# The second layer's attention: q and k laid out per head through memory, 128-wide projection tiles, 64-column heads

**Trace summary.** How to read it: one execution, slowest core, us unless ns; L and a number is a source line. 1 busy time by engine, 2 the same in 40 slices (tenths; PEclk the granted TensorE clock), 3 DMA queues, 4 the chain that set the end, 5 groups by cost and what they waited for, 6 DMA issues and landing times. The chain is left out here.

```text
span 1024.1 us, 19407 instructions
## 1 busy us (share of the span) xinstructions
PE 889.1 (87%) x6454; PEld 793.4 (77%) x6454; DVE 669.2 (65%) x1717; ACT 442.6 (43%) x903; POOL 222.2 (22%) x234
## 2 busy tenths in 40 slices
PE   3469887799999958899999999946999799999994
PEld 2346555799999956788889888735878699999994
DVE  2447665766666555477878787745666577887771
ACT  2346655433333325555664566412201245555551
POOL 4511110200000020213222312311000134444542
PEclk9668889799999978899999999985689899999998
DMA  3983550000000000000000000003400256666751
GB/s 97 281 194 98 111 125 15 2 1 1 2 0 0 1 0 1 2 1 1 2 1 1 0 0 1 2 0 80 135 17 24 93 179 203 201 215 225 227 168 15
DMA packets 28373, 69.67 MB, mean 68 GB/s; under 512 B 7962, under 2 KB 20026, under 8 KB 25914
## 3 DMA queue, kind: packets, MB, share of 16 engines
q1 hardware_dynamic: 21402, 60.77, 19.6%
q0 software_dynamic: 6912, 8.13, 4.0%
HBM read 57.75 MB, written 11.14 MB: 67 GB/s over the span
## 5 line engine op out<-in xcount | busy, mean ns | idle before, releaser
L637 DVE SCALAR_TENSOR_TENSOR ta_sq<-ta_sq,causal 128x512 f32<-128x512 f32 x96 | 66.6, 707 | 51.2 <-ACT ta_sq L546 49.5
L183 POOL TENSOR_TENSOR rstd<-vareps,neg_half 128x2 f32<-128x2 f32 x32 | 23.3, 728 | 322.3 <-DVE vareps L161 322.2
L546 ACT ACTIVATE ta_sq<-bank 128x512 f32<-128x512 f32 x96 | 56.3, 599 | 64.8 <-PE bank L440 64.5
L2017 POOL DMA_INDIRECT out<-ec_y,ec_ids x32 | 54.3, 1697 | 93.0 <-ACT ec_y L2269 88.1
L1000 DVE SCALAR_TENSOR_TENSOR h<-bank,re_comb,h 128x192 f32<-128x192 f32 (+1 forms) x128 | 47.5, 413 | 40.7 <-PE bank L823 39.2
L2169 PE MATMUL bank<-ec_wd,ec_act_e 128*128 128x192 f32 x384 | 70.2, 326 | 0.0
L440 PE MATMUL bank<-ta_qs,ta_ks 96*128 96x256 bf16 x192 | 40.2, 309 | 33.0 <-DMA ta_ks<-qk_parts 28.6
L2448 DVE TENSOR_TENSOR ec_wgu_low<-ec_wgu,ec_wgu_high 128x512 fp32r<-128x512 f32 x96 | 66.3, 694 | 2.8
L879 ACT ACTIVATE re_relu<-bank 128x512 f32<-128x512 f32 x56 | 33.4, 596 | 78.3 <-PE bank L785 78.1
L2156 PE MATMUL bank<-ec_xgt_high,ec_wgu_high 128*128 128x256 f32 x192 | 60.4, 315 | 2.4 <-DVE ec_xgt_high L2454 2.4
L2169 PEld LDWEIGHTS bank<-ec_wd,ec_act_e 128*128 128x128 f32 x384 | 61.8, 190 | 0.0
(11 more groups left out here) (273 smaller groups left out, 2741.5 us busy)
## 6 DMA issues: line engine op xcount, KB each, us to landing
ec_wgu<-in_wgu SPq DMA_DIRECT2D x16, 1536.0 KB, 7.7
ec_wd<-in_wd SPq DMA_DIRECT2D x16, 576.0 KB, 3.7
qk_parts<-ta_parts SPq DMA_DIRECT2D x8, 576.0 KB, 3.0
ta_ks<-qk_parts SPq DMA_DIRECT2D x48, 96.0 KB, 4.5
ta_qs<-qk_parts SPq DMA_DIRECT2D x8, 288.0 KB, 3.8
w<-in_w SPq DMA_DIRECT2D x1, 1792.0 KB, 7.7
w<-in_w SPq DMA_DIRECT2D x1, 1728.0 KB, 11.7
ta_qs<-qk_parts SPq DMA_DIRECT2D x8, 192.0 KB, 4.2
```

Source lines behind the costliest of these rows:

```text
L546: act.activation(sq[:, (AJ * s + hd) % NSQ, :, :], pscore[hd % 2][:, :].rearrange("p (t n) -> p t n", t=TT), ACT.Square, bias=1.0, scale=0 ...
L637: dve.scalar_tensor_tensor(out=one, in0=one, scalar=1.0, in1=m.causal[:, :, :], op0=ALU.add, op1=ALU.mult).then_inc(weighted, 1)
L2017: pool.indirect_dma_start(out[:, :], bass.IndirectOffsetOnAxis(ap=ids[:, s, t:t + 1], axis=0), y[:, s, t, :], None, compute_op=ALU.add).th ...
```

**Starting point.**

| what | value |
|---|---|
| time, median of 3 runs | 1020.95 us (1020.79 to 1023.0) |
| the profiled execution: its time | 1025.92 us |
| its span | 1024.1 us |
| PE busy, of the span | 889.1 us (87%) |
| DVE busy | 669.2 us (65%) |
| ACT busy | 442.6 us (43%) |
| POOL busy | 222.2 us (22%) |
| mean granted TensorE clock | 0.914 |
| DMA `qk_parts<-ta_parts` (first layer), 576 KB | 3.0 us from issue to landing |
| DMA `ta_qs<-qk_parts` (first layer), 288 KB | 3.8 us from issue to landing |

**Reference program.**

```python
xz = x @ W_up                                   # 192 -> 2 * 288
x_mlstm, z = jnp.split(xz, 2, axis=-1)
x_conv = silu(causal_conv(x_mlstm, conv_w, conv_b))   # 4 taps along the tokens
q = x_conv @ Wq; k = x_conv @ Wk; v = x_mlstm @ Wv
ig = concat(q, k, v) @ Wi + bi
fg = concat(q, k, v) @ Wf + bf
log_D = cumsum(log_sigmoid(fg))[:, None] - cumsum(log_sigmoid(fg))[None] + ig   # lower triangle
D = exp(log_D - max(log_D))
C = (q_head @ (k_head / sqrt(36)).T) * D
normalizer = maximum(abs(C.sum(-1)), exp(-max_log_D)) + 1e-6
h = (C / normalizer) @ v_head
h = headwise_layernorm(h) * norm_w
out = ((h + skip * x_conv) * silu(z)) @ W_down
```

**Change tried.**

- q and k are projected in 5 tiles of 128 columns. The two gates' weights for q and k are folded into a spare range of q/k tile 2, those for v into the mixed up tile, so the separate gate projection is gone.
- Each q/k tile is split into a high and a low part, stored to `head_parts` in memory, and loaded back per head: three 36-row parts stacked on 108 rows, (high, high, low) for q and (high, low, high) for k. A head's scores are then fp32r matmuls over 108 rows; the mask on GpSimd is gone.
- The up projection has 5 tiles of 128 columns, and the 64 channels beyond the first 128 hold high and low parts stacked: 5 matmuls a tile instead of 6, and 7 a tile for q/k instead of 9.
- v comes straight from x with W_up @ Wv made once at the start, in fp32r, with a column of sums (for the mean) beside each head's 36.
- Each head has 64 columns of values, two heads (a pair) side by side in PSUM; `attend` works on pairs, on 4 `ct` buffers.
- In the head norm, the square moves to ScalarE, the mean comes from the extra column, and the product with `zact` moves to GpSimd.

```diff
+                scratch = a["head_parts"]
+                flat = lambda x: x.bitcast(F32)
+
+                def place(b, s):
+                    if not isinstance(b, int) or b > 0:
+                        sp.wait_ge(qk_loaded[1 - s], (b + s) * (LOADS // 2))
+                        pass_gate(sp, m)
+                    for part, tile, ready in ((0, qk_high, qk_raised), (1, qk_low, qk_split)):
+                        for i, (k, rows_, first) in enumerate(((slice(2, 3), 2 * REST, 2 * P), (slice(0, 2), P, 0),
+                                                               (slice(3, 5), P, 2 * P + 2 * REST))):
+                            sp.wait_ge(ready, 3 * b + i + 1)
+                            n = rows_ * (k.stop - k.start)
+                            sp.dma_start(scratch[part, first:first + n, :].rearrange("(k p) t -> p k t", p=rows_),
+                                         flat(tile[0:rows_, k, :])).then_inc(qk_stored, 16)
+                    pass_gate(sp, m)
+                    sp.wait_ge(qk_stored, STORES * (b + 1))
+                    pass_gate(sp, m)
+                    over(sp, scored, MH * (b - 1))
+                    for dst, of, order in ((qs, 0, (0, 0, 1)), (ks, INNER, (0, 1, 0))):
+                        for at, part in enumerate(order):
+                            sp.dma_start(flat(dst[at * MD:(at + 1) * MD, s, :, :]),
+                                         scratch[part, of:of + INNER, :].rearrange("(h f) t -> f h t", f=MD)
+                                         ).then_inc(qk_loaded[s], 16)
+
+                place(0, 0)
+                place(1, 1)
+                with sp.Fori(1, B // 2) as j:
+                    place(j * 2, 0)
+                    place(j * 2 + 1, 1)
...
+                def gate_out(b, s):
+                    pool.wait_ge(out_steps, OUTS * (b + 1))
+                    pool.wait_ge(z_act, b + 1)
+                    pool.tensor_tensor(gated[:, 0:2, :], gated[:, 0:2, :], zact[:, s, 0:2, :], ALU.mult)
+                    pool.tensor_tensor(gated[0:REST, 2, :], gated[0:REST, 2, :], zact[0:REST, s, 2, :],
+                                       ALU.mult).then_inc(gated_ready, 1)
...
+                def five(out, high, low, rhs_high, rhs_low):
+
+                    pe.matmul(out, high[0], rhs_high[0], start=True, stop=False)
+                    pe.matmul(out, low[0], rhs_high[0], start=False, stop=False)
+                    pe.matmul(out, high[0], rhs_low, start=False, stop=False)
+                    pe.matmul(out, high[1], rhs_high[1], start=False, stop=False)
+                    return pe.matmul(out, low[1], rhs_high[1], start=False, stop=True)
+
...
-                def gate_proj(b, s):
-                    if isinstance(b, int) and b == 0:
-                        pe.wait_ge(gw_copied, 1)
-                    pe.wait_ge(x_act, b + 1)
-                    pe.wait_ge(z_copied, 2 * b + 2)
-                    over(pe, cols_ready, b)
-                    for j in range(2 * KI):
-                        part, i = j // KI, j % KI
-                        rhs = xm[:, s, i, CONV_K - 1:XP] if part else xconv[:, s, i, :]
-                        last = pe.matmul(misc[0:GATE_W, 0:T], gw[:, part, i, :], rhs,
-                                         start=(j == 0), stop=(j == 2 * KI - 1))
-                    last.then_inc(gates_done, 1)
...
                 def qk(b, s, first=0, end=3):
 
                     for pair in range(first, end):
                         bank = (misc, w0, w1)[pair]
                         if pair == 0:
-                            pe.wait_ge(gate_steps, GATE * b + 1)
-                            pe.wait_ge(xconv_split, b + 1)
+                            pe.wait_ge(mix_copied, b + 1)
+                            over(pe, cols_ready, b)
+                            pe.wait_ge(xc_split, b + 1)
                             if isinstance(b, int) and b == 0:
                                 pe.wait_ge(w_split, 3)
                         if pair == 1:
-                            over(pe, out_steps, OUTS * (b - 1))
-                        for j in range(2):
-                            g = (2 * pair + j) % MG
-                            wt = (2 * pair + j) // MG
-                            f = slice(g * GR, (g + 1) * GR)
-                            for i in range(KI):
-                                last = matmul_split(pe, bank[0:GR, j * T:(j + 1) * T],
-                                                    (wqk_high[:, wt, i, f], wqk_low[:, wt, i, f]),
-                                                    (xconv_high[:, i, :], xconv_low[:, i, :]),
-                                                    start=(i == 0), stop=(i == KI - 1))
+                            pe.wait_ge(x_copied, b + 1)
+                            pe.wait_ge(z_copied, b + 1)
+                            over(pe, hc_ready, b - 1)
+                        for j, i in enumerate(((2,), (0, 1), (3, 4))[pair]):
+                            o, f = bank[:, j * T:(j + 1) * T], slice(i * P, (i + 1) * P)
+                            for k in range(2):
+                                pe.matmul(o, wqk_high[:, k, f], xc_high[:, k, :], start=(k == 0), stop=False)
+                                pe.matmul(o, wqk_low[:, k, f], xc_high[:, k, :], start=False, stop=False)
+                                pe.matmul(o, wqk_high[:, k, f], xc_low[:, k, :], start=False, stop=False)
+                            last = pe.matmul(o, wqk_rest[:, f], xc_rest[:, :], start=False, stop=True)
                         last.then_inc(qk_done, 1)
 
                 def v(b, s):
-                    pe.wait_ge(k_copied, b + 1)
+                    pe.wait_ge(qk_split, 3 * b + 3)
+                    over(pe, out_steps, OUTS * (b - 1))
+                    if isinstance(b, int) and b == 0:
+                        pe.wait_ge(w_split, 5)
                     for t, bank in enumerate((w0, w1)):
-                        at = CONV_K - 1 + t * P
-                        for i in range(KI):
-                            last = pe.matmul(bank[:, 0:INNER], xm[:, s, i, at:at + P], m.wv[:, i, :],
-                                             start=(i == 0), stop=(i == KI - 1))
+                        tok = slice(t * P, (t + 1) * P)
+                        o = bank[:, 0:MH * VW]
+                        pe.matmul(o, x_high[:, 0, tok], wv_high[:, 0, :], start=True, stop=False)
+                        pe.matmul(o, x_high[:, 0, tok], wv_low[:, 0, :], start=False, stop=False)
+                        pe.matmul(o, x_low[:, tok], wv_high[:, 0, :], start=False, stop=False)
+                        pe.matmul(o, x_high[:, 1, tok], wv_high[:, 1, :], start=False, stop=False)
+                        last = pe.matmul(o, x_high[:, 1, tok], wv_low[:, 1, :], start=False, stop=True)
...
                 def score(b, s, hd):
                     n = MH * b + hd
                     over(pe, weighted, n - 1)
-                    g = hd // MGH
-                    pe.matmul(pscore[hd % 2][:, 0:T], kT[:, s, g, 0:P], qm[:, s, hd, :], start=True, stop=True)
-                    pe.matmul(pscore[hd % 2][:, T:TRI], kT[:, s, g, P:T], qm[:, s, hd, P:T],
+                    pe.matmul(pscore[hd % 2][:, 0:T], ks[:, s, hd, 0:P], qs[:, s, hd, :], start=True, stop=True)
+                    pe.matmul(pscore[hd % 2][:, T:TRI], ks[:, s, hd, P:T], qs[:, s, hd, P:T],
                               start=True, stop=True).then_inc(scored, 1)
 
-                def attend(b, s, hd):
-                    g = hd // MGH
-                    pe.wait_ge(weighted, MH * b + hd + 1)
-                    if hd % MGH == 0:
-                        over(pe, o_copied, MG * b + g)
-                    end = hd % MGH == MGH - 1 or hd == MH - 1
-                    va = v_diag[:, s, :, hd * MOUT:(hd + 1) * MOUT]
-                    pe.matmul(po[0:MOUT, 0:T], va[:, 0, :], ct[:, hd % 3, 0:T], start=(hd % MGH == 0), stop=False,
-                              skip_group_check=True)
-                    pe.matmul(po[0:MOUT, P:T], va[:, 1, :], ct[:, hd % 3, T:TRI], start=False, stop=end,
-                              skip_group_check=True).then_inc(summed, 1)
+                def attend(b, s, p):
+                    pe.wait_ge(weighted, MH * b + 2 * p + 2)
+                    over(pe, o_copied, PAIRS * b + p)
+                    for t, (at, first) in enumerate(((0, 0), (T, P))):
+                        for j in range(2):
+                            hd = 2 * p + j
+                            ins = pe.matmul(po[j * VCOL:(j + 1) * VCOL, first:T], v_cols[:, s, t, hd, :],
+                                            ct[:, hd % 4, at:at + T - first], start=(t == 0), stop=(t == TT - 1),
+                                            skip_group_check=True)
+                            if t == TT - 1:
+                                ins.then_inc(summed, 1)
 
                 def main(b, s, nxt, ahead, prev):
-                    pe.wait_ge(q_masked, b + 1)
```

(146 more changed lines are left out.)

565 lines of the change are left out of this document (315 added, 250 removed).

**Predicted.** TensorE was taken to bound the stage, then VectorE: a batch of 29 us instead of 34.4, 5.4 us over 7.5 batches. So 1021 - 40 + 3 = 984 us; predicted 982 us, range 958 to 1004.

**After the run.** New time over old: 1.061, so slower.

The changed kernel takes 1084.8 us (median of 4 runs, 1083.76 to 1085.69) against 1021.98 us beside it: a ratio of 1.061, 95% interval 1.059 to 1.064. It is 62.8 us slower.

What follows compares the result with a forecast made beforehand.

Steps and rivals of the forecast that it cites:

- the way through memory: q/k stores and loads per batch: 12 to 15 us expected; over 22 us would give 1035 us; slower overall had 0.08.
- TensorE bounds the stage; a batch repeats after 34.4 us: In the changed stage, TensorE is busy nearly throughout at full clock and sets the 34.4 us batch.
- TensorE's savings: Per batch, scores, attends, gate projection, q/k, up and v get cheaper: TensorE falls by 14 us, to 20.
- Then VectorE bounds, 26.5 us, with waits 29 us: In the changed stage VectorE becomes the bound at about 26.5 us per batch, 29 us with waits between engines.
- small ones: Small splits VectorE gains per batch beside the three q/k splits (1.8 us); no size of their own was given.
- The clock may dip; at 0.85 TensorE would still be under VectorE: Once TensorE rests its clock may dip; at 0.85 it would need 24 us per batch, still under VectorE.
- The start: Making more weights at the start, while TensorE has half a clock, loses 3 us.

**Why the prediction was wrong.**

The forecast was 982 us (958 to 1004), faster with a chance of 0.89. The kernel took 1084.8 us, 6.1% slower.

**The main cause.** The time of a batch in this stage is set by a loop of hand-offs that closes in VectorE's queue once per batch: convolution, silu and split, q/k and gates, gated product, gate scans, input norm, up projection, convolution. In the kernel before a steady batch took 34.4 us; TensorE was busy 96% of the time and looked like the bound. The change took work from TensorE and lengthened the loop to 40.9 us. The test of the first half: with 36 matmuls per batch (4.2 us) left out of the kernel before, the time fell from 1022.9 to 1019.4 us only. TensorE then waited for VectorE instead, and in most batches it ran at half clock for some microseconds ahead of or in the up projection; the two batches that kept the full clock took 33.5 and 33.8 us instead of 34.3 to 34.4. So at most 0.8 of the 4.2 us came through.

**Two things made the loop longer.**
- The clock. TensorE, now idle 30% of the steady stretch, was granted a mean clock of 0.76 instead of 1.00, and the blocks that lie in the loop ran partly at 1.2 GHz: q/k matmuls 0.21 us apart instead of 0.12, the up projection 5.1 us instead of 3.0. With 115 to 131 useless matmuls per batch in the gaps the clock was 1.00 in the steady batches and the time 1061.4 to 1062.0 us: 23 of the 63 us lost came back by doing more work. The Trainium skill ("TensorE: Matmul & The Clock Gate", Part 1) says that the clock has a half and a full rate and that activity releases the full one; the trace agrees, with 0.41 us for a matmul's record after a wait and 0.28 us later in the same block.
- New hand-offs. The q/k tiles stand as one block between heads 3 and 4, because q and k need time for the way through memory; VectorE and ScalarE take their parts of it one after the other and wait in between, and the gates now come out of that block instead of a separate projection that needed only the activated x_conv. From the low part of x_conv to the gated product it took 8.3 us, before 4.0; at the full clock still 6.8 us, so that some 2.8 us per batch are the block's. This is read from the traces: the run that was to test it, with four of the five q/k tiles two heads later, brought the link down to between 5.5 and 6.2 us but made others longer, as the loads came late. A second hand-off was tested: with the square back on VectorE and two steps put where VectorE waited, at the full clock, the low part of x_conv came 5.9 instead of 8.4 us after the convolution, and the time fell from 1062.0 to 1047.6 us.

With both, what is left of the 63 us, 25 us, was not taken apart by a run. The traces put 6.6 us in the start (more weights made), 7.7 us in the end, and 1.6 us in each of seven batches; in the batches the link from the low part of x_conv to the gated product is the one that is still clearly longer than before (7.4 us against 4.0), and one batch has 2.2 us of idle time on VectorE for which the trace names no cause.

**Point by point.**
- "TensorE bounds the stage; a batch repeats after 34.4 us", so that a batch gets shorter as TensorE's work does, down to VectorE's time: the step that failed. Busy nearly throughout at the full clock was read as the bound. A second bound, a round of hand-offs, was not looked for, although VectorE, busy 26 of 34 us, stood in it with its waits. The batch went to 40.2 us instead of 29.
- TensorE's savings: scores 0.35 us per head instead of the 0.2 expected, the attends as a pair 0.87 us instead of 0.65, q/k, up and v as expected at the full clock; the down projection, which the sum left alone, went from 1.9 to 2.7 us. About right, and worth nothing.
- "Then VectorE bounds, 26.5 us, with waits 29 us": the items named in that sum (27 less 3.4 and 0.8, plus 1.8) give 24.6 us, and the 1.9 us of small ones were not named. VectorE's busy time was 27.5 us in a batch of 40.2 us (143.88 of 210 us), against 26.4 in 34.4 before. It didn't fall, as GpSimd's product with silu(z) runs beside its scans: the first took 1.67 us instead of 0.68. The Trainium skill ("GPSIMD Engine Reference", section 1, Specifications) says that GpSimd shares its SBUF interfaces with VectorE, with contention for instructions with two SBUF inputs; the scan has two, and with the product back on VectorE it took 0.69 us. Yet that gave 1083.5 us, nothing: the product's own time took its place. The waits were the real error: 2.5 us were allowed, 13 came.
- "The clock may dip; at 0.85 TensorE would still be under VectorE": the dip was deeper, and it was judged by TensorE's sum where it acts through the loop.
- The rival named, the way through memory: not the cause where it stands. Without the stores and loads of six batches the kernel took 1089.0 us. It acts through the order: with four of the five q/k tiles projected two heads later, TensorE waited 12 us for the loads in 205 us, and the time was 1104.9 us.
- The start cost 6.6 us instead of 3; the end, 7.5 us more, was not in the sum: the granted clock was 0.62 there (690 to 757 us), against 0.88 in the end of the stage before the change (636 to 698 us).

**What to carry to other kernels.**

Before removing work from an engine that is busy all the time, follow one value round the pipeline, from a step of one batch to the same step of the next. Any such round adds up to the period; what counts is whether each step starts as soon as the one before it in the round ends. If it does, the round is a bound of its own, and less work outside it gains next to nothing. A quick test is to leave some of that work out, time it, and look at the clock of the batches one by one. An engine that gives up its place as the bound may lose its clock too, and then each of its steps in the loop gets dearer; a part that moves to another engine must be judged by the waits of its two hand-offs, not by its own duration.

**What the runs showed of the hardware.**

- 131 matmuls per batch without use made the kernel 2.2% faster (1084.8 to 1061.4 us), with the granted clock of the launch at 0.92 instead of 0.84 and at 1.00 in the steady batches; 72 of them, with gaps of up to 2.4 us left ahead of one block, gave 0.6%.
- In the kernel before with 36 matmuls fewer, a wait of 2.2 us was followed by 4 us at a granted clock of 0.57, and the work in them took 3.7 us instead of 2.0; after waits as long two other batches kept the full clock.
- Two attends in 64-column tiles side by side took 0.87 us at the full clock, eight records, against 1.30 us one after the other.
- VectorE's scan over 8 rows of 256 took 1.67 us beside a GpSimd product and 0.68 us alone; a product with two inputs 0.94 us instead of 0.41.
- 2.95 MB per batch of q/k traffic (23.60 MB in eight batches) in the steady batches (a DMA share of 0.28) cost no time that could be measured: without that of six batches the kernel was 0.4% slower, not faster.
